# Interaction tower on one core: work moved between GpSimd, VectorE and ScalarE, and two pairs of copies merged

## What was changed

GpSimd's product of distance 3 covers three of the four blocks; that of block 3 becomes two VectorE instructions of 128 columns, ahead of pair products 6 and 7. ScalarE makes nine of layer 2's inputs, VectorE seven. The two halves of block 2 are copied by one ScalarE instruction, at the place of the second, and U's four copies become one.

```diff
-BY_SCALAR = 6
+BY_SCALAR = 9
...
-        ps = [ctx.enter_context(nc.psum_tensor(f"ps{i}", [P, BANK], f32)) for i in range(8)]
-        ps_x, ps_pairs, ps_misc, ps_z = ps[0:4], ps[4], ps[5], ps[6:8]
+        ps_xs = ctx.enter_context(nc.psum_tensor("ps_xs", [P, 4, BANK], f32))
+        ps = [ctx.enter_context(nc.psum_tensor(f"ps{i}", [P, BANK], f32)) for i in range(4)]
+        ps_x, ps_pairs, ps_misc, ps_z = [ps_xs[:, i, :] for i in range(4)], ps[0], ps[1], ps[2:4]
...
-                    inner_product(nc.gpsimd, t, d, 0, NK).then_inc(inner_ready, 1)
+                    inner_product(nc.gpsimd, t, d, 0, NK if d < FB - 1 else NK - 1).then_inc(inner_ready, 1)
...
+            def far_product(t, c):
+                dve.wait_ge(xt_ready, turn(t, NK - 1, c))
+                dve.wait_ge(inner_done, t)
+                nc.vector.tensor_tensor(inner[:, c, NK - 1, 1, 2 * P:3 * P], x_bank(NK - 1, c)[:, 3 * P:4 * P],
+                                        columns(t, NK - 1, c)[:, 0:P], ALU.mult).then_inc(far_ready, 1)
...
+                    if t and n in (6, 7):
+                        far_product(t, n - 6)
                     product(t, n)
...
+            def evacuate_both(t, k):
+                act.wait_ge(block_done, turn(t, k, NC - 1))
+                nc.scalar.activation(xt[:, t % 2, :, BANK * k:BANK * (k + 1)], ps_xs[:, 0:NC, :],
+                                     ACT.Copy).then_inc(xt_ready, NC)
...
-                for j in range(NK):
-                    u = ps_misc[:, :].rearrange("p (i j l o) -> p j l o i", i=FB, j=NK, l=2)[:, j, :, :, :]
-                    last = nc.scalar.activation(u_sb[:, s % 2, :, :, FB * j:FB * (j + 1)], u, ACT.Copy)
-                last.then_inc(u_ready, 1)
+                nc.scalar.activation(u_sb[:, s % 2, :, :, :].rearrange("p l o (j i) -> p (l o) j i", j=NK),
+                                     ps_misc[:, :].rearrange("p (i j m) -> p m j i", i=FB, j=NK),
+                                     ACT.Copy).then_inc(u_ready, 1)
...
-                if more:
-                    evacuate(t + 1, 2, 0)
                 top_slot(t, 2)
                 clip(t, "B")
                 if more:
-                    evacuate(t + 1, 2, 1)
+                    evacuate_both(t + 1, 2)
                 if steps:
                     scale_u(t - 1)
...
                     pe.wait_ge(inner_ready, (FB - 1) * t)
+                    pe.wait_ge(far_ready, NC * t)
```

More of the change, by code:

```diff
@@ L178, in tower @@
         inner_ready = sem("inner_ready")
+        far_ready = sem("far_ready")
         inner_done = sem("inner_done")
```

## The computation

```python
e = jnp.stack([tbl_0[ids[:, 0]], ..., tbl_15[ids[:, 15]]], axis=1)   # 2048 x 16 x 256
...
for i in range(n_layers):                                            # 3 layers
    z = jnp.einsum('bfe,bge->bfge', x, xk).reshape(B_, F_ * F_, E_)
    z = jnp.swapaxes(z, 1, 2)
    z = jnp.einsum('bcl,oc->bol', z, Ws[i]) + bs[i][None, :, None]
    z = jax.nn.relu(z)
    z = jnp.sum(z, axis=-1)
    outs.append(z)
    xk = jnp.broadcast_to(z[:, :, None], (B_, F_, E_))
...
h = jnp.concatenate([z, dense_ctx], axis=1)
h = jnp.maximum(h @ W_top1 + b_top1, 0.0)
h = jnp.maximum(h @ W_top2 + b_top2, 0.0)
y = h @ W_top3
```

## Baseline

| | |
|---|---|
| median of three runs | 584.87 us (584.6 to 586.73) |
| profiled execution | 585.18 us, span 583.4 us |
| busy: TensorE, VectorE, ScalarE, GpSimd | 87%, 94%, 84%, 80% |
| VectorE, one pair product (128x2048) | 2281 ns, x190 |
| GpSimd, one gather | 959 ns, x256; 0.30 us between two |
| ScalarE, one copy of a block half (128x512) | 590 ns, x128 |
| ScalarE, one square (128x2048) | 1.90 us |
| from one tile's first pair product to the next, at 286.72, 320.83 and 355.12 us | 34.1 and 34.3 us |

### Its profile

How to read it: one execution, slowest core, us unless ns; L and a number is a source line. 1 busy time by engine, 2 the same in 40 slices (tenths; PEclk the granted TensorE clock), 3 DMA queues, 4 the chain that set the end, 5 groups by cost and what they waited for, 6 DMA issues and landing times.

```text
span 583.4 us, 11125 instructions
## 1 busy us (share of the span) xinstructions
PE 506.6 (87%) x4116; PEld 231.1 (40%) x4116; DVE 550.7 (94%) x310; ACT 491.6 (84%) x1468; POOL 467.1 (80%) x311
## 2 busy tenths in 40 slices
PE   1699788888889898998989899898989989898977
PEld 1344343333434443443434344343434434343434
DVE  1799999999999999999999999999999999999884
ACT  1344989898998999899999989999998999999864
POOL 6778978889797988979798887979788897998320
PEclk9999999999999999999999999999999999999979
DMA  3533032130303122030312213031221303010000
GB/s 94 157 90 101 15 105 65 52 94 19 109 19 92 55 64 83 28 109 10 103 44 74 73 39 108 9 106 32 82 65 51 95 20 108 21 38 10 2 0 0
DMA packets 16228, 35.56 MB, mean 61 GB/s; under 512 B 7272, under 2 KB 7791, under 8 KB 16175
## 3 DMA queue, kind: packets, MB, share of 16 engines
q0 software_dynamic: 12288, 33.57, 20.0%
q1 hardware_dynamic: 3886, 1.28, 0.9%
HBM read 34.83 MB, written 0.01 MB: 60 GB/s over the span
## 4 chain that ended last, share of the span: by engine, by line
PE 31%; POOL 25%; DVE 22%; issue 12%; ACT 10%; DMA 0%; DVEq 0%; POOLq 0%; ACTq 0%
POOL gathered L263 15%; DVE prods L352 13%; PE ps L684 12%; POOL inner L238 9%; DVE zprods L371 8%; PE ps L654 6%; PE ps L782 6%; ACT zprods L516 5%; PE ps L729 3%; PE ps L774 2%; PE ps L716 2%; ACT zprods L531 2%; ACT xt L457 1%; ACT relus L484 1%; DMA idx<-in_ids 0%
## 5 line engine op out<-in xcount | busy, mean ns | idle before, releaser
L352 DVE TENSOR_TENSOR prods<-ps,xt 128x2048 f32<-128x2048 f32 x190 | 423.5, 2281 | 6.7 <-ACT xt L457 6.7
L263 POOL DMA_INDIRECT gathered<-in_tbl,idx x256 | 245.5, 959 | 78.4 <-issue 72.7
L516 ACT ACTIVATE zprods<-zprods,bias_sb 128x256 f32<-128x256 f32 x476 | 236.3, 508 | 0.0
L684 PE MATMUL ps<-prods,w_sb 128*32 128x512 f32 x1520 | 205.0, 605 | 21.1 <-DVE prods L352 21.0
L238 POOL TENSOR_TENSOR inner<-xt 128x3072 f32<-128x3072 f32 (+2 forms) x45 | 204.7, 4583 | 2.7 <-ACT xt L457 2.3
L654 PE MATMUL ps<-ident,gathered 128*128 128x128 f32 x512 | 84.0, 290 | 39.0 <-DVE prods L352 21.4
L371 DVE TENSOR_TENSOR zprods<-ps,u_sb 128x2048 f32<-128x2048 f32 (+1 forms) x60 | 112.9, 1881 | 3.5 <-ACT zt L525 3.5
L457 ACT ACTIVATE xt<-ps 128x512 f32<-128x512 f32 x128 | 75.4, 590 | 34.6 <-PE ps L654 34.6
L654 PEld LDWEIGHTS ps<-ident,gathered 128*128 128x128 f32 x512 | 57.1, 147 | 112.1 <-issue 101.2
L516 ACT ACTIVATION_READ_ACCUMULATOR zprods<-zprods,bias_sb 128x1 f32 x476 | 95.8, 201 | 0.0
L729 PEld LDWEIGHTS ps<-pick_sb,relus 128*128 128x128 f32 x544 | 66.8, 191 | 53.4 <-ACT relus L484 32.0
(11 more groups left out here) (49 smaller groups left out, 197.0 us busy)
## 6 DMA issues: line engine op xcount, KB each, us to landing
gathered<-in_tbl,idx POOLq DMA_INDIRECT x256
wt<-in_w_top SPq DMA_DIRECT2D x1, 512.0 KB, 4.3
idx<-in_ids SPq DMA_DIRECT2D x1, 128.0 KB, 2.2
zt<-in_dense SPq DMA_DIRECT2D x1, 128.0 KB, 3.8
wt<-in_w_top SPq DMA_DIRECT2D x1, 128.0 KB, 3.9
squares<-in_w_row SPq DMA_DIRECT2D x1, 128.0 KB
out_y<-y SPq DMA_DIRECT2D x5, 1.5 KB
ident<-in_identity SPq DMA_DIRECT2D x1, 64.0 KB, 1.9
```

What stands on the lines that cost most here:

```text
L263: pool.indirect_dma_start(out=gathered[:, t % 2, f, :], out_offset=None, in_=tables[f], in_offset=bass.IndirectOffsetOnAxis(ap=idx[:, F * ...
L352: nc.vector.tensor_tensor(piece(prods[:, pair(t, f, g, c) % RING, :]), over_f(x_bank(g, c)[:, :]), over_g(columns(t, f, c)), ALU.mult).the ...
L516: last = nc.scalar.activation(z, z, ACT.Relu, bias=bias12_sb[:, o:o + 1], accum_out=zt[:, s, O + o:O + o + 1])
L684: last = nc.tensor.matmul(ps_pairs[ROWS * q:ROWS * (q + 1), :], w0_sb[:, part, c, :], made[:, BANK * q:BANK * (q + 1)], start=(part == c = ...
```

## Expected

The prediction took the loop from the B clip through ScalarE's copy of block 1 to VectorE's first product to set the period. Adding 0.8 us per tile over 14 tiles, +11 us, it gave 596 us, range 585 to 605 us.

## On the chip

New time over old: 1.0483, so slower.

The changed kernel takes 613.29 us (median of four runs, 612.35 to 618.12); the kernel before, timed beside it, 585.13 us. The ratio is 1.0483, 95% interval 1.0452 to 1.0513: 28 us slower. The profiled execution took 612.39 us, its span is 610.6 us. Ratios compare fast executions alone; this matters only for the run with the too large filler, where two of four were slow and the ratio is that of the other two (636.62 and 643.34 us).

What follows compares the result with a forecast made beforehand.

Steps and rivals of the forecast that it cites:

- VectorE's first product of a tile waits for ScalarE's copy of block 1, and that loop sets the period: Chain from the B clip through six layer-2 inputs and layer sums to block 1's copy; VectorE already waits 0.46 us.
- A tile of the kind read gets 1.6 us longer: ScalarE between B clip and block 1's copy: three inputs add 1.2 us, block 2's moved first-half copy 0.4 us.
- The other tiles absorb so much that 0.8 us per tile is left on average: In tiles with other top-layer jobs, TensorE waits behind the clip and VectorE's slack absorb part, leaving 0.8 us average.
- VectorE's and GpSimd's savings are off the path: VectorE saves about 0.3 us per tile, GpSimd 0.6 us; neither is on the loop where it closes.
- the 14 of the forecast: The 14 tiles over which the average of 0.8 us per tile was summed, giving +11 us.
- The sum holds no term for TensorE's clock: The forecast added only ScalarE's loop time, 0.8 us per tile over 14 tiles; it gave TensorE's clock no size.
- 11 us of loop: Growth of the loop through block 1's copy: 0.8 us per tile on average over 14 tiles, +11 us.

Runs made afterwards that it cites:

- the run with the too large filler: Changed kernel plus six 32x512 matmuls that nothing reads, on TensorE ahead of its wait for a tile's first product: 645.82 us, 1.0898 of the kernel before.

## Review

### Why the prediction was right in direction and too small

The main cause is the three layer-2 inputs that ScalarE makes in addition. They stand between the clip of group B and the copy of block 1, in a loop that VectorE's first product of the next tile closes. With them put back to VectorE and all the rest of the change kept, the kernel took 592.39 us, 1.0086 of the kernel before instead of 1.0483; alone in the kernel before they made it 1.0228. The merged copy of block 2 puts another 0.5 us into the same loop: with that copy split again and the inputs kept on ScalarE, the kernel took 601.39 us, 1.0261. With both, TensorE idles 2.67 us in the tile shown and then runs at half speed, which costs more time.

- *VectorE's first product of a tile waits for ScalarE's copy of block 1, and that loop sets the period.* Right. The wait grew from 0.46 to 2.62 us in the tile that answers to the one read for the prediction. With three layer sums moved behind that copy, and ScalarE's work unchanged, the kernel came down from 1.0483 to 1.0152.
- *A tile of the kind read gets 1.6 us longer: 1.2 for the inputs, 0.4 for the copy of block 2's first half that moves behind the clip.* Right. With TensorE's clock held up by filler (matmuls that nothing reads, put into its gap) the tile took 35.80 us against 34.11; with the inputs alone 35.32, and with the changed kernel's copy of block 2 split again 35.31.
- *The other tiles absorb so much that 0.8 us per tile is left on average.* Too small, and spread over too many tiles. Three tiles in a row took 101.97 us before and 105.79 in the changed kernel with the clock held up by filler, 1.27 us per tile. The other two kinds of tile absorbed something, but less than was taken: they grew by 1.2 us (33.57 to 34.75) and by 0.95 us (34.29 to 35.24). Ten tiles grew so; the four ahead of them, which the 14 of the forecast took in, grew by 0.24 to 0.33 us each.
- *VectorE's and GpSimd's savings are off the path.* Right. VectorE does 5 us less and GpSimd 8 us less, and both wait instead: GpSimd's first inner products of the tiles from 270 to 378 us waited 13.8 us for ScalarE's copies, where they waited for none before. With the inputs back on VectorE, the two small products became part of the path in one tile of three (33.57 to 33.96 us).
- *The sum holds no term for TensorE's clock.* This is the step that failed most. The longer wait leaves TensorE idle as well, 2.67 us in the tile shown, and it then runs at 1.2 GHz: a granted clock of 0.51 over the next 6 us, with 1.94 us for a contraction that takes 1.06. In the tile behind it VectorE then waits 2.1 us for ScalarE's copy of z. With matmuls that nothing reads filling 1.90 us of that gap from tile 6 on, the granted clock stayed at 1.00 there, three tiles came down from 110.04 to 105.79 us, and the kernel took 1.0347 of the kernel before instead of 1.0483. Of the 4.25 us between those two, 1.75 are in the one tile of the three whose fall followed no long gap. The Trainium skill, TensorE: Matmul & The Clock Gate, section "What's actually happening", has the two levels and says that the gate follows how busy the array has lately been; the trace agrees with a gap in front of the fall, though not in every case (last section).

The 27.2 us between the two profiled spans divide so. The start, up to the first product at 185.82 us (184.73 before), is 1.1 us longer. The ten tiles from there to the last tile's first product took 360.17 us (545.99 - 185.82) against 340.04 (524.77 - 184.73): 20.1 us. Of these 13.1 are the loop, by the lengths of 35.80, 35.24 and 34.75 us that the tiles have with the clock held up (four, three and three tiles, 353.2 us in all); the remaining 7.0 are put down to the half speed. From there to the end it is 64.6 us against 58.6, 6.0 us more. The mean granted clock is 0.84 there, with three stretches at half speed, and 0.91 in the kernel before, which has one; how much of the 6.0 us is the clock was not measured apart.

So 11 us of loop were forecast and some 13 came. The clock's 7.0 us and the 6.0 us at the end of the kernel, nearly half of the loss, had no term, and the measured 613.29 us lies above the range of 585 to 605 us.

### What to carry to other kernels

Moving work to an engine with idle time is no gain if the work lands where that engine does not idle. Here ScalarE's idle time in the kernel before, 2.45 us in five waits from 290 us on, lay ahead of the B clip (the last row); from there to block 1's copy at 320.22 us it had none, and that is where the work was put, in the loop. ScalarE's timeline of the kernel before:

```profile
295.37 0.60 ACT L490 ACTIVATE u_all<-ps 128x512 f32<-128x512 f32 x1 [0.33 <-PE ps L738]
...
305.45 0.58 ACT L541 ACTIVATE h<-ps,bt 128x384 f32<-128x384 f32 x1 [0.72 <-PE ps L774]
...
310.04 0.60 ACT L457 ACTIVATE xt<-ps 128x512 f32<-128x512 f32 x1 [0.25 <-PE ps L654]
311.39 0.58 ACT L544 ACTIVATE h<-ps,bt 128x384 f32<-128x384 f32 x1 [0.76 <-PE ps L782]
312.36 0.69 ACT L484 ACTIVATE relus<-ps,bias0x 128x512 f32<-128x512 f32 x1 [0.39 <-PE ps L684]
```

Before sizing such a change, follow the chain once around and ask of every moved or merged instruction whether it stands between the two ends; merging two copies at the place of the later one also moves the earlier one into the loop. And when the loop feeds TensorE, price the idle time that a longer wait gives it, because the matmuls behind it may run at half speed.

### What was not expected of the hardware

TensorE also fell to half speed without a long gap. In the changed kernel (its timeline, then its granted clock) it was idle for 0.66 us at 287.83 and the matmuls from 289.3 on slow down in the midst of work:

```profile
288.49 0.91 PE L790 MATMUL ps<-ztop,wt 64*128 64x384 f32 x2 [0.66 <-ACT relus L502]
289.33 1.56 PE L699 MATMUL ps<-prods,w_sb 128*32 128x512 f32 x8
...
292.21 1.65 PE L790 MATMUL ps<-ztop,wt 64*128 64x384 f32 x2
```

```profile
290.00:296.00 6.00, 6.00 (x27) 0.50 0.37 109
```

In the run with 1.90 us of filler matmuls the same wait of 0.66 us ahead of the same matmuls (at 291.19 us) is followed by full speed, 1.00 from 284 to 300 us. What set off this fall is open.

The other surprise is the price of a matmul with 32 output rows. Six of them into one quarter of the output, 12 passes (the trace shows two for each matmul), took 5.31 us, 0.44 us a pass; eight spread over the four quarters, 16 passes, took 1.90 us, 0.12 us a pass, both at a granted clock of 1.00. So matmuls in different quarters ran side by side here. The Trainium skill, TensorE: Matmul & The Clock Gate, section "Part 3: Packing small matmuls — row/col tiling", says that small tiles of the array work concurrently, and the two fillers agree (0.12 us a pass against 0.44).
